# Feed-forward of a decoder layer: the row chain's step, the banks of the first products, and the last four tiles' quantised halves

**Profile.** How to read it: one execution, slowest core, us unless ns; L and a number is a source line. 1 busy time by engine, 2 the same in 40 slices (tenths; PEclk the granted TensorE clock), 3 DMA queues, 4 the chain that set the end, 5 groups by cost and what they waited for, 6 DMA issues and landing times. The chain is left out here.

```text
span 1615.8 us, 23949 instructions
## 1 busy us (share of the span) xinstructions
PE 1549.0 (96%) x7520; PEld 1072.6 (66%) x7520; DVE 1228.1 (76%) x2242; ACT 1186.8 (73%) x1962; POOL 1267.7 (78%) x1141
## 2 busy tenths in 40 slices
PE   8999999999999988999999999999999978999996
PEld 3577787787788756666666666766666536666664
DVE  2489989878877756788978888788888666767773
ACT  2454556778755435999999889989998937878875
POOL 0487787787787724999999999999999949988850
PEclk9999999999999998999999999999999999999999
DMA  7324241333312015111311041102202130100000
GB/s 242 119 75 87 85 94 47 113 115 121 118 40 100 25 29 166 40 46 30 113 41 56 24 121 43 33 20 55 64 13 89 74 125 1 40 28 27 27 15 26
DMA packets 57191, 110.24 MB, mean 68 GB/s; under 512 B 9245, under 2 KB 13597, under 8 KB 56683
## 3 DMA queue, kind: packets, MB, share of 16 engines
q1 hardware_dynamic: 55488, 107.64, 22.3%
q10 hardware_dynamic: 1578, 1.07, 0.2%
HBM read 71.26 MB, written 18.88 MB: 56 GB/s over the span
## 5 line engine op out<-in xcount | busy, mean ns | idle before, releaser
L1443 POOL TENSOR_TENSOR x_p_lo<-x_p,x_p_hi 128x1024 fp32r<-128x1024 f32 x255 | 603.0, 2397 | 59.3 <-ACT x_p_hi L1209 34.4
L1345 DVE TENSOR_REDUCE x_maxes<-x_ps_a 128x1 f32<-128x1024 f32 x252 | 306.9, 1218 | 114.4 <-PE x_ps_a L1544 110.7
L1172 ACT ACTIVATE x_p<-x_ps_b,x_any_valid 128x1024 f32<-128x1024 f32 x256 | 284.8, 1113 | 55.8 <-PE x_ps_b L1524 49.7
L1209 ACT ACTIVATE x_p_hi<-x_p 128x1024 fp32r<-128x1024 f32 x256 | 271.2, 1060 | 6.3
L1524 PE MATMUL x_ps_b<-x_Q,x_K 103*128 103x512 f32 x512 | 218.9, 509 | 12.1 <-ACT x_p L1172 10.0
L1584 PE MATMUL x_ps_o<-x_p_hi,x_V 128*96 128x512 f32 x512 | 208.6, 407 | 2.7 <-POOL x_p_lo L1443 2.1
L1585 PE MATMUL x_ps_o<-x_p_lo,x_V 128*96 128x512 f32 x512 | 201.3, 393 | 0.0
L1544 PE MATMUL x_ps_a<-x_K,x_Q 99*128 99x512 f32 x504 | 164.5, 407 | 4.7 <-POOL x_Q L1431 2.8
L1524 PEld LDWEIGHTS x_ps_b<-x_Q,x_K 103*128 103x128 f32 x512 | 87.5, 191 | 106.3 <-issue 58.8
L447 ACT ACTIVATE a_aT_hi<-a_ps_a 128x512 fp32r<-128x512 f32 x64 | 38.3, 598 | 153.8 <-PE a_ps_a L732 124.2
L458 ACT ACTIVATE a_work<-a_ps_s,a_neg_max,a_q_r 128x128 f32<-128x128 f32 x256 | 113.9, 464 | 7.9 <-DVE a_neg_max L553 7.7
(11 more groups left out here) (291 smaller groups left out, 4009.5 us busy)
## 6 DMA issues: line engine op xcount, KB each, us to landing
shared<-in_L_ffn_w_gate SPq DMA_DIRECT2D x16, 512.0 KB, 4.1
shared<-in_L_ffn_w_up SPq DMA_DIRECT2D x16, 512.0 KB, 4.2
shared<-in_L_ffn_w_down SPq DMA_DIRECT2D x16, 512.0 KB, 4.2
shared<-in_ctx SPq DMA_DIRECT2D x8, 1024.0 KB, 7.4
x_scratch<-rows SPq DMA_DIRECT2D x31, 256.0 KB, 2.0
x_Q<-x_q_hi SPq DMA_DIRECT2D x112, 64.0 KB, 2.0
shared<-in_L_attn_out_w SPq DMA_DIRECT2D x6, 1024.0 KB, 7.8
ffn_quant<-shared SPq DMA_DIRECT2D x24, 256.0 KB, 4.6
```

The source lines that it names most:

```text
L1172: act.activation(p[:, v % 3, :, :], ps_b[:, :, :], ACT.Exp, scale=any_valid[:, b % 2:b % 2 + 1]).then_inc(exp_ready, 1)
L1209: act.activation(p_hi[:, r], p[:, v % 3], ACT.Copy).then_inc(hi_ready, 1)
L1345: dve.tensor_reduce(out=maxes[:, c % 2, 3 + r:4 + r], in_=scores_bank(n)[:, :, :], axis=mybir.AxisListType.XY, op=ALU.max).then_inc(max_re ...
L1443: pool.tensor_tensor(out=p_lo[:, v % 3, blocks], in0=p[:, v % 3, blocks], in1=p_hi[:, r, blocks].bitcast(F32), op=ALU.subtract)\
```

**Starting point.**

| what | before |
|---|---|
| median of three runs | 1614.92 us |
| the profiled execution: its time, its span | 1617.68 us, 1615.8 us |
| feed-forward's first work of TensorE | 1301.9 us into the span |
| TensorE busy, share of the span | 1549.0 us, 96% |
| TensorE in 1301.9 to 1331.3 us: busy, granted clock | 22.77 of 29.40 us, 0.88 |
| TensorE in one tile in the middle, 1440.14 to 1457.56 us | 17.26 of 17.42 us, 1.00 |
| TensorE in 1575 to 1616 us | 27.70 of 41.00 us, 0.92 |

**Task.**

```
def act_quant(x):
    scale = 128 / clip(max(abs(x), axis=-1), 1e-5)
    return clip(round(x * scale), -128, 127) / scale
def bitlinear(x, w):   return einsum('bsh,oh->bso', act_quant(x), weight_quant(w))
def h_bitlinear(x, w): return einsum('bsh,oh->bso', act_quant(fwht(x)), weight_quant(w))
gate = bitlinear(x, w_gate)
up = bitlinear(x, w_up)
intermediate = silu(gate) * up
return h_bitlinear(intermediate, w_down)          # x = layernorm of the layer's rows
```

**Patch.** Three parts, all in the feed-forward. First, the row chain: the normalisation goes from step 1 of the tile before to its step 0, maximum and rounding from step 2 to step 1, the statistics from step 3 to step 2, and the reciprocal root from step 0 to the step 3 before it; the loop begins one step earlier. Second, the gate and up products of steps 0 to 9 go to the two `ps_t` and the two `ps_z` banks in turn, which are idle then. Third, in the last four tiles the transposes of half 1 go to the gate's bank (`ps_last`), and VectorE makes the copy of half 0 (`zqT[:, 0]`) in place of ScalarE; in the last tile VectorE also quantises half 1.

```diff
+        ps_last = ps_g[:, :].bitcast(BF16).rearrange("p (a n) -> p a n", a=8)
-        steps = range(-1, NQ + 22)
+        FILL = 10
+        steps = range(-2, NQ + 22)
+        def gate_bank(c):
+            return ps_t[c % 2] if c < FILL else ps_g
+        def up_bank(c):
+            return ps_z[c % 2] if c < FILL else ps_u
+        LAST = TILES - 4
+        VECTOR_HALVES = (TILES - 1,)
...
 ScalarE
-                if i == 1 and quarter(c, 17):
+                if i == 1 and quarter(c, 17) and (c - 17) // 4 < LAST:
                     act.activation(zqT[:, 0], ps_q[:, :, :], ACT.Copy, bias=1.0 - QB).then_inc(zqT_ready, 1)
-                    act.activation(gate[:, c % 2, :], ps_g[:, :], ACT.Silu, ...)
+                    act.activation(gate[:, c % 2, :], gate_bank(c)[:, :], ACT.Silu, ...)
-                if i == 1 and 1 <= n + 1 < TILES:
+                if i == 0 and 1 <= n + 1 < TILES:
                     act.activation(h[:, :], xt[m % XR], ACT.Identity, scale=ln_rstd[:, :], bias=ln_bias[:, :])
-                if i == 2 and 1 <= n + 1 < TILES:
+                if i == 1 and 1 <= n + 1 < TILES:
                     act.activation(hr[:, :], h[:, :], ACT.Copy, scale=h_max[:, 2:3], bias=MAGIC).then_inc(hr_ready, 1)
...
-                if i == 0 and quarter(c, 16):
+                if i == 0 and quarter(c, 16) and (c - 16) // 4 not in VECTOR_HALVES:
                     quantise((c - 16) // 4, 1)
 VectorE
+            def quantise(m):
+                part = zr[:, m % 2, 1024:2048]
+                dve.wait_ge(z_max_ready, 4 * (m + 1))
+                dve.tensor_scalar(part, part, z_max[:, 3:4], MAGIC, ALU.mult, ALU.add).then_inc(half_round_ready, 1)
+                dve.wait_ge(half_round_ready, vector_halves(m) + 1)
+                dve.wait_ge(zqT_made, 2 * m)
+                dve.tensor_scalar(zq[:, 1024:2048], part, MAGIC + QB - 1.0, 0.0, ALU.subtract, ALU.min).then_inc(half_zq_ready, 1)
+                if i == 1 and quarter(c, 17) and (c - 17) // 4 >= LAST:
+                    m = (c - 17) // 4
+                    dve.wait_ge(zqT_made, 2 * m + 1)
+                    dve.wait_ge(down_ready, 4 * (m - 1) + 2)
+                    dve.tensor_scalar(zqT[:, 0], ps_q[:, :, :], 1.0 - QB, None, ALU.add).then_inc(zqT_ready, 1)
+                if i == 0 and quarter(c, 16) and (c - 16) // 4 in VECTOR_HALVES:
+                    quantise((c - 16) // 4)
-                    dve.tensor_scalar(zqT[:, 1], ps_q[:, :, :], 1.0 - QB, None, ALU.add).then_inc(zqT_ready, 1)
+                    if m in VECTOR_HALVES:
+                        dve.tensor_scalar(zqT[:, 1], ps_last, -1.0, 1.0 - QB, ALU.mult, ALU.add).then_inc(zqT_ready, 1)
+                    else:
+                        dve.tensor_scalar(zqT[:, 1], ps_last if m >= LAST else ps_q[:, :, :], 1.0 - QB, None, ALU.add)...
-                if i == 1 and 1 <= n + 1 < TILES:
+                if i == 0 and 1 <= n + 1 < TILES:
                     dve.tensor_scalar(ln_bias[:, :], mv[:, 0:1], ln_rstd[:, :], -1.0, ALU.mult, ALU.mult)
-                if i == 2 and 1 <= n + 1 < TILES:
+                if i == 1 and 1 <= n + 1 < TILES:
                     dve.tensor_reduce(out=h_max[:, 0:1], in_=h[:, :], axis=AXX, op=ALU.max, apply_absolute_value=True)
-                if i == 3 and n + 2 < TILES:
+                if i == 2 and n + 2 < TILES:
                     dve.bn_stats(out=stats[:, :], in_=xt[m % XR]).then_inc(stats_ready, 1)
 GpSimd
-                if i == 0 and 1 <= n + 1 < TILES:
-                    pool.wait_ge(var_ready, n + 1)
+                if i == 3 and n + 2 < TILES:
+                    pool.wait_ge(var_ready, n + 2)
 TensorE
+                    if c < FILL + 2:
+                        pe.wait_ge(silu_ready, c - 1)
                     (transposes to ps_t)
-                    if c >= 1:
+                    if c >= FILL:
                         pe.wait_ge(silu_ready, c)
+                    elif c >= 2:
+                        pe.wait_ge(silu_ready, c - 1)
                     (gate products to gate_bank(c))
-                    if c >= 1:
+                    if c >= FILL:
                         pe.wait_ge(f_ready, c)
+                    elif c >= 2:
+                        pe.wait_ge(f_ready, c - 1)
                     (up products to up_bank(c))
...
-                    else:
-                        pe.wait_ge(zqT_ready, 2 * m + 1)
+                    elif m < LAST:
+                        pe.wait_ge(zqT_ready, 2 * m + 1)
+                    else:
+                        pe.wait_ge(silu_ready, NQ)
+                    bank = ps_last if i and m >= LAST else ps_q
```

More of the change, by code:

```diff
@@ L1708, in phase_feed_forward @@
                              "z_max_ready"))
+        half_round_ready, half_zq_ready = sem("half_round_ready"), sem("half_zq_ready")
         z_round_ready, zq_ready, zqT_made, zqT_ready, down_ready, out_ready = (
             sem(n) for n in ("z_round_ready", "zq_ready", "zqT_made", "zqT_ready", "down_ready", "out_ready"))
-        steps = range(-1, NQ + 22)
+        FILL = 10
[4 more added lines that the diff above has]
+            return ps_z[c % 2] if c < FILL else ps_u
         def quarter(c, lag):
@@ L1721, in phase_feed_forward, with own_halves, vector_halves @@
         VECTOR_TILES = (0, TILES - 1)
+        LAST = TILES - 4
+        VECTOR_HALVES = (TILES - 1,)
+        def own_halves(m):
+            return 2 * m - len([k for k in VECTOR_HALVES if k < m])
+        def vector_halves(m):
+            return len([k for k in VECTOR_HALVES if k < m])
         def between_quarters(eng, n, q):
@@ L1774, in quantise @@
                 act.activation(part, part, ACT.Copy, scale=z_max[:, 3:4], bias=MAGIC).then_inc(z_round_ready, 1)
-                act.wait_ge(z_round_ready, 2 * m + half + 1)
+                act.wait_ge(z_round_ready, own_halves(m) + half + 1)
                 if m >= 1:
@@ L1802, in _ @@
                         act.wait_ge(f_ready, c - 1)
-                    act.activation(gate[:, c % 2, :], ps_g[:, :], ACT.Silu, scale=gate_scale[:, n % 2:n % 2 + 1])\
+                    act.activation(gate[:, c % 2, :], gate_bank(c)[:, :], ACT.Silu, scale=gate_scale[:, n % 2:n % 2 + 1])\
                         .then_inc(silu_ready, 1)
-                if i == 1 and 1 <= n + 1 < TILES:
+                if i == 0 and 1 <= n + 1 < TILES:
                     m = n + 1
@@ L1826, in _ @@
                     if m >= 2:
-                        act.wait_ge(zq_ready, 2 * (m - 1))
+                        act.wait_ge(zq_ready, own_halves(m - 1))
+                    if m - 2 in VECTOR_HALVES:
+                        act.wait_ge(half_zq_ready, vector_halves(m - 1))
                     act.activation(zr[:, m % 2, j * 512:(j + 1) * 512], ps_z[c % 2][:, :], ACT.Copy).then_inc(zr_ready, 1)
@@ L1874, in _ @@
                         if m >= 1:
-                            dve.wait_ge(z_round_ready, 2 * m)
+                            dve.wait_ge(z_round_ready, own_halves(m))
+                        if m - 1 in VECTOR_HALVES:
+                            dve.wait_ge(half_round_ready, vector_halves(m))
                         dve.tensor_scalar(z_max[:, 3:4], z_max[:, 2:3], up_scale[:, m % 4, 1:2], None, ALU.mult)\
@@ L1888, in _ @@
                         dve.wait_ge(down_ready, 4 * m)
-                    dve.tensor_scalar(zqT[:, 1], ps_q[:, :, :], 1.0 - QB, None, ALU.add).then_inc(zqT_ready, 1)
+                    if m in VECTOR_HALVES:
+                        dve.tensor_scalar(zqT[:, 1], ps_last, -1.0, 1.0 - QB, ALU.mult, ALU.add).then_inc(zqT_ready, 1)
+                    else:
+                        dve.tensor_scalar(zqT[:, 1], ps_last if m >= LAST else ps_q[:, :, :], 1.0 - QB, None, ALU.add)\
+                            .then_inc(zqT_ready, 1)
                 if quarter(c, 10):
@@ L1927, in _ @@
                         dve.wait_ge(fC_ready, 4 * (n - 2) + 2 * (i // 2) + 2)
-                    dve.tensor_tensor(out=f[:, n % 2, i * 512:(i + 1) * 512], in0=ps_u[:, :], in1=gate[:, c % 2, :], op=ALU.mult)\
+                    dve.tensor_tensor(out=f[:, n % 2, i * 512:(i + 1) * 512], in0=up_bank(c)[:, :], in1=gate[:, c % 2, :], op=ALU.mult)\
                         .then_inc(f_ready, 1)
@@ L1975, in _ @@
                     cols = slice(i * 512, (i + 1) * 512)
-                    if c >= 1:
+                    if c >= FILL:
                         pe.wait_ge(silu_ready, c)
+                    elif c >= 2:
+                        pe.wait_ge(silu_ready, c - 1)
                     for k in range(DC):
-                        last = pe.matmul(ps_g[:, :], hqT[:, n % 2, k, :], wg[:, k, cols], start=(k == 0), stop=(k == DC - 1))
+                        last = pe.matmul(gate_bank(c)[:, :], hqT[:, n % 2, k, :], wg[:, k, cols], start=(k == 0), stop=(k == DC - 1))
                     last.then_inc(gate_ready, 1)
-                    if c >= 1:
+                    if c >= FILL:
                         pe.wait_ge(f_ready, c)
```

(20 more changed lines are left out.)

**Effect.** New time over old: 1.0052, so slower.

The changed kernel takes 1624.76 us (median of four, 1623.91 to 1626.03). The ratio to the kernel before is 1.0052, with a 95% interval of 1.0038 to 1.0066: 8.4 us slower. I had forecast 7.8 us off. The profiled execution took 1623.91 us, its span is 1622.1 us, 6.3 us more than the one before.

A forecast was written before the change was run, and what follows sets the result against it. The prediction took TensorE to bound the feed-forward where the change acts. Start 4.3, steady tiles -1.5 and tail 5 summed to 7.8 us off 1614.9, so 1607.1 us, between 1600 and 1613.

The forecast's parts named there:

- the start: First tiles: earlier rows and two banks end the waits for tiles 3 and 4's rows, lead 1.5 us by tile 2; 4.3 us gained.
- the steady tiles: Eleven middle tiles: ScalarE's normalisation delays its copy of half 0; wait of 0.16 us becomes about 0.3 us; 1.5 us lost.
- the tail: Last four tiles: second bank ends transposes' waits, about 2.4 us in tiles 13 and 14; last products start sooner; 5 us gained.
- The way to a slower time: ScalarE's later copy costs eleven steady tiles 0.8 us each, start gains nothing, tail keeps 2.5 us: 1621.4 us; chance 0.05.
- VectorE's sums hold the products: At the start, VectorE still makes tile 0's between-block sums, 5.1 us, among the first products, so some waits remain.
- The 2.6 us: Last tile: VectorE quantises half 1 beside ScalarE, so the last products start about 2.6 us sooner.

**Why the prediction was wrong.**

The change was forecast to take 7.8 us off and cost 8.4 us (ratio 1.0052, 1.0038 to 1.0066). The main cause is one operation: ScalarE's row normalisation, moved into the step in which ScalarE also quantises half 1 of an earlier tile's inner row, and behind which it must copy that tile's transposed half 0 in time for TensorE. With that operation alone put back into the next step, and everything else of the change kept, the kernel was 10.7 us faster than with the whole change (ratio to the kernel before 0.9986, 0.9973 to 0.9998, instead of 1.0052), and the period of a middle tile fell from 18.03 to 17.28 us. The row chain's moves alone, without banks and tail, cost 10.3 us (ratio 1.0064). Against the forecast's three terms the profiled executions missed 8 us at the start, 5 us in the steady tiles and 2 us in the tail.

- **The steady tiles: right mechanism, wrong size.** The prediction had ScalarE's copy of half 0 come later by the normalisation's time, use up 0.53 us of slack, and leave a wait of about 0.3 us in place of one of 0.16 us: 1.5 us lost. The wait was 0.91 us in a middle tile, ten such waits were 10.2 us together (the first, 1.89 us, comes ahead of the first output), and the period grew by 0.60 us, from 17.43: 5.4 us over the first nine periods, 6.5 us to tile 11's output. The step that failed is that this term counted the operation's own time and put what it waits for at nothing. At its new place its bias is not there: VectorE makes the bias behind the low part of the transform's quarter (`fT_lo`), and that waits for ScalarE's high part (`fT_hi`) of the same step. ScalarE's whole list stood for it, about 0.4 us in a middle tile (from the gate ahead of it to the copy 4.88 us, and 4.47 with the normalisation at the end of the step). With the normalisation moved to the end of the same step, where the bias is there, the wait was 0.49 us and the period 17.61 us: the part that the prediction had priced, 0.14 us a tile, measured 0.18, and the part that it left out 0.42. The way to a slower time that the prediction named, 0.8 us in each of eleven tiles, was this one; it was priced at 1621.4 us and given one chance in twenty.

  The Trainium skill, "PSUM — Partial Sum Buffer", section "Engine vs sequencer instructions", states that ScalarE, VectorE and GpSimd work their queues strictly in order. The trace agrees: ScalarE did nothing for 3.69 us in tile 4 while the operation at its head waited.
- **The start: 4.3 us forecast, 3.75 us lost.** The prediction had the earlier rows and the two banks end the waits for the rows of tiles 3 and 4, and leave a lead of 1.5 us by tile 2. Those two waits did go. But counted from the cross-attention's last residual addition, TensorE took up tile 2's rows after 23.8 us (23.5 before), tile 3's 0.8 us sooner than before, and tile 4's 2.0 us later. The step that failed here is that the earlier chain would keep its lead: it took GpSimd's reciprocal root for granted. In the change the root stands behind the next block sums in GpSimd's list, and VectorE waited 3.63 us for it before it could make its next product. With the row chain moved alone the lead at tile 3's rows was 3.8 us, and behind the same wait, 4.93 us there, tile 4's rows were 1.2 us late. With the root one step earlier in that list the wait was 0.78 us, the first output came 3.6 us sooner than with the whole change, 2.6 of them at this place, and the kernel was 5.0 us faster (in the profiled executions 1.4 us of that lie in the tail, with a higher granted clock). The last 1.7 us of the loss, between tile 4's rows and the first output, are mostly the steady tiles' cause come early: TensorE waited 1.89 us for the copy of tile 0's half 0, and 0.31 with the normalisation put back.

  The granted clock has a part in the start too: up to tile 1's rows it was 0.70 in the changed kernel and 0.83 with the root moved, and the stretch took 11.2 and 9.9 us. Even so the first output never came 4.3 us sooner in any run; with the root moved it came when it had before (75.21 and 75.07 us). The two banks, for their part, gave 0.5 us to the first output when run without the row chain: the waits for products went, those for rows grew from 5.0 to 8.1 us. With the row chain moved they showed no gain (first output after 78.82 us with them and 77.47 without, at granted clocks of 0.91 and 0.96). The prediction's remark that VectorE's sums hold the products fits this; it was not carried into the price of the banks.
- **The tail: 5 us forecast, 3.0 us gained, and the last tile partly by luck.** Banks and tail without the row chain took 4.4 us off between tile 11's and tile 15's outputs, and 4.4 us off the kernel (ratio 0.9973, 0.9962 to 0.9983). Tile by tile it gave nothing for tile 12, as forecast, 1.3 and 0.3 us for 13 and 14 (2.4 us forecast together), and 2.9 us for the last (2.6 us forecast). In the changed kernel tile 12 took 1.5 us longer, 15.32 against 13.81 us, at a granted clock of 0.89 against 1.00.

  The 2.6 us were to come from an earlier start of the last sixteen products. From ScalarE's first pass over the last tile to these products it took 6.06 us without the row chain and 6.41 before, so they started only 0.35 us sooner (5.18 us in the changed kernel's profile): both halves' transposes and tile 14's last products stand ahead of them in TensorE's list. The larger part is that they ran 3.61 us without the row chain and 4.38 us in the changed kernel, against 5.40 us before, at a granted clock of 0.93 and 0.77 against 0.62 in the last tile's stretch. The prediction has no such term, and how much of it the moves bring is not shown: with the tail as before and only the row chain moved, these products ran 4.53 us at 0.73.

What stays open: the timed kernel with the normalisation put back lies between the kernel before and the kernel without the row chain (0.9986 and 0.9973), though its profiled feed-forward is as short as the latter's; the intervals overlap, and whether the row chain's remaining parts bring anything was not settled. No run has both the normalisation put back and the root moved ahead, so what the earlier rows would give at the start by themselves is not shown.

**What to carry to other kernels.**

Before an operation is moved ahead in an engine that works its list in order, look up when each of its operands is ready at the new place, not only how long it takes: a wait at the head of the list delays all that is behind it. Then find the first result behind it that the bounding engine waits for, and its slack: here 0.53 us of slack met 0.72 us of operation and about 0.4 us of wait. And an extra bank helps only if the engine that must empty and refill it has time to spare; here 2.4 us of waits for products went and 3.1 us more of waits for rows came, whose chain runs through the same engine: ScalarE's normalisation for tile 2 waited 3.42 us for VectorE's bias.

**What the runs showed of the hardware.**

VectorE rounds a half tile faster than ScalarE: 0.75 and 0.69 us for its two passes over 128x1024, where ScalarE takes 1.15 us for each. The Trainium skill, "VectorE: DVE Perf Modes", section "The perf-mode tier table (the rule you actually need)", states that a `tensor_scalar` on 32-bit data in SBUF runs at twice the plain rate. The trace goes that way, short of the factor: VectorE's reduction of as many elements, an operation that the same table keeps at the plain rate, takes 1.22 us, 1.6 and 1.8 times as long.

The granted clock does not follow a wait in the same way each time: behind the same wait of 2.68 us in tile 12 it was 0.89 over that tile with the whole change, and TensorE ran for about 3 us at its lower level, 1.2 GHz (a group of four transposes took 1.06 us there and 0.60 us otherwise), and it stayed at 1.00 in the four other runs that have the tail's moves. That alone is 1.5 us of the changed kernel's profiled time. At the start it differed as much: from the last residual addition to tile 1's rows it was 0.70 with the whole change, 0.83 with the root moved and 1.00 with the normalisation put back, and the stretch took 11.2, 9.9 and 10.0 us.
